# Linear-attention scores with both heads' masked keys as the stationary operand, and a later turn of x on odd tiles

**Trace summary.** One profiled execution on the slowest core, in us unless ns is written; L12 is line 12 of the kernel. 1 busy time (PEld: TensorE's weight loads), 2 busy tenths in 40 slices (PEclk: granted clock), 3 DMA queues, 4 the chain that ended last, 5 costly groups with the idle time before them and its releaser, 6 DMA issues.

```text
span 876.6 us, 32564 instructions
## 1 busy us (share of the span) xinstructions
PE 782.9 (89%) x13540; PEld 718.6 (82%) x13540; DVE 547.1 (62%) x1430; ACT 407.9 (47%) x977; POOL 397.6 (45%) x496
## 2 busy tenths in 40 slices
PE   8878898988998989998986999999999999999860
PEld 7777887888887878887875999899999999999860
DVE  3355756848677576776759636854565456654875
ACT  5445454545555554554633334643454344433471
POOL 3553266464564736656377562232332223234440
PEclk9999899999999999999988999999999999999995
DMA  6867344443444434543452533743236323417389
GB/s 198 262 204 229 109 116 139 124 115 104 123 138 124 119 99 124 152 119 101 111 182 60 167 74 50 198 119 52 30 87 168 71 44 96 118 23 200 96 226 319
DMA packets 106892, 113.73 MB, mean 130 GB/s; under 512 B 11166, under 2 KB 102596, under 8 KB 106768
## 3 DMA queue, kind: packets, MB, share of 16 engines
q1 hardware_dynamic: 91136, 94.27, 35.0%
q0 software_dynamic: 15360, 17.35, 11.0%
q10 hardware_dynamic: 272, 0.26, 0.1%
HBM read 51.91 MB, written 52.04 MB: 119 GB/s over the span
## 4 chain that ended last, share of the span: by engine, by line
PE 76%; ACT 6%; issue 6%; DVE 6%; DMA 5%; SPq 1%; POOL 1%; DVEq 0%; POOLq 0%; ACTq 0%
PE bS L1075 7%; PE bS L1007 6%; PE bS L1009 6%; PE bS L1008 6%; PE bQ L1009 5%; PE bQ L1007 5%; PE bQ L1008 5%; PE bV L1007 4%; PE bY L1007 3%; PE bY L1116 3%; PE bY L1008 3%; PE bY L1009 3%; PE bV L1009 3%; PE bV L1008 3%; PE bY L1104 3%
## 5 line engine op out<-in xcount | busy, mean ns | idle before, releaser
L655 POOL DMA_INDIRECT sums<-y,to x64 | 110.1, 1720 | 214.7 <-ACT y L871 166.4
L594 POOL DMA_INDIRECT slots<-x1g,idx_g x128 | 126.8, 991 | 34.6 <-issue 33.7
L1007 PE MATMUL bS<-inT_hi,w_lo 128*128 128x512 f32 (+1 forms) x320 | 112.9, 353 | 3.0 <-ACT hid L919 2.8
L1009 PE MATMUL bS<-inT_hi,w_hi 128*128 128x512 f32 (+1 forms) x320 | 111.6, 349 | 0.0
L1008 PE MATMUL bS<-inT_lo,w_hi 128*128 128x512 f32 (+1 forms) x320 | 111.6, 349 | 0.0
L1075 PE MATMUL bS<-q_exp,kT 32*64 32x64 f32 x4096 | 67.6, 233 | 28.0 <-issue 26.0
L863 ACT ACTIVATE hid<-bS 128x512 f32<-128x512 f32 x96 | 57.4, 598 | 71.7 <-PE bS L1009 71.7
L1389 DVE TENSOR_TENSOR s_sb<-bS,chunk_mask 128x1024 f32<-128x1024 f32 x64 | 77.8, 1215 | 17.2 <-PE bS L1075 17.0
L1075 PEld LDWEIGHTS bS<-q_exp,kT 32*64 32x64 f32 x4096 | 54.4, 131 | 36.6 <-issue 28.5
L1409 DVE TENSOR_TENSOR r<-bV,x_sb 128x264 f32<-128x264 f32 x64 | 27.5, 430 | 85.3 <-PE bV L1009 85.1
L1007 PE MATMUL bY<-w_hi,hid_lo 128*128 128x256 f32 x256 | 75.7, 296 | 1.1 <-DVE hid_lo L1612 1.0
(11 more groups left out here) (192 smaller groups left out, 2266.4 us busy)
## 6 DMA issues: line engine op xcount, KB each, us to landing
v_two<-v_own SPq DMA_DIRECT2D x256, 64.0 KB
slots<-rows SPq DMA_DIRECT2D x16, 544.0 KB, 5.2
x_sb<-in_L_attn_X SPq DMA_DIRECT2D x16, 512.0 KB, 4.4
w_raw<-in_L_ffn_wi SPq DMA_DIRECT2D x8, 1024.0 KB, 5.8
w_raw<-in_L_ffn_wo SPq DMA_DIRECT2D x8, 1024.0 KB, 5.7
sums<-x1g SPq DMA_DIRECT2D x16, 512.0 KB, 3.1
xin<-in_L_attn_X SPq DMA_DIRECT2D x15, 512.0 KB, 4.2
rows<-slots SPq DMA_DIRECT2D x14, 544.0 KB, 4.1
```

The costliest lines, as they stand in the source:

```text
L594: pool.indirect_dma_start(slots, bass.IndirectOffsetOnAxis(ap=idx_g[:, j:j + 1], axis=0), x1g[:, half * TPS + t, :], None, bounds_check=la ...
L655: pool.indirect_dma_start(sums, bass.IndirectOffsetOnAxis(ap=to[n % 2][:, j:j + 1], axis=0), y[n % 2][:, j, :], None, compute_op=ALU.add). ...
L1007: pe.matmul(o, w_lo, y_hi, start=first, stop=False)
L1009: return pe.matmul(o, w_hi, y_hi, start=False, stop=last)
```

**Old kernel.**

- median of 3 runs: 877.04 us (876.33 to 877.43)
- the profiled execution: 878.33 us, span 876.6 us
- granted TensorE clock, mean: 0.966
- PE busy: 782.9 us, 89%
- PE weight loads busy: 718.6 us, 82%
- VectorE busy: 547.1 us, 62%
- ScalarE busy: 407.9 us, 47%
- GpSimd busy: 397.6 us, 45%
- chain that ended last, PE's share: 76%
- score matmuls (L1075): 4096 passes, 67.6 us busy, 28.0 us idle before them

**Task.**

```python
# X: 16 x 512 x 256
Q = (X @ Wq).reshape(Bv, Lv, H, d)          # H = 16, d = 16
K = (X @ Wk).reshape(Bv, Lv, H, d)
V = (X @ Wv).reshape(Bv, Lv, H, d)
W = jnp.cumsum(jnp.einsum('blhd,blhe->blhde', K, V), axis=1)
Y = jnp.einsum('blhd,blhde->blhe', Q, W).reshape(Bv, Lv, Dv)
x = _layernorm(X + Y @ Wo)
# then: route to experts, gelu(x @ wi) @ wo per expert, combine, add, layernorm
```

**Change tried.** The scores take the keys, not the queries, as the operand with the other head's rows at zero: `k_exp` holds both heads' masked keys of a chunk side by side, 128 stationary columns, so one pass gives both heads' scores (32 passes a tile for 64). The expanded queries go; ScalarE evicts the turned keys twice, each with a mask as scale. On odd tiles TensorE turns the next pair's x behind the values' projection, not at the head of the slot, and ScalarE copies it out behind the values' eviction.

```diff
--- before.py
+++ after.py
@@ -199,8 +199,7 @@
         xin = [att.sb(f"xin{p}", [P, TPS, D]) for p in range(SPG)]
         xT_hi = [att.sb(f"xT_hi{i}", [P, KD, PAIR], F32R) for i in range(2)]
         xT_lo = [att.sb(f"xT_lo{i}", [P, KD, PAIR], F32R) for i in range(2)]
-        q_exp = att.sb("q_exp", [P, KD, 2, PAIR])
-        kT = att.sb("kT", [P, KD, P])
+        k_exp = att.sb("k_exp", [P, KD, CHUNKS, 2, CH])
         s_sb = [att.sb(f"s_sb{i}", [P, 4, KD * CHUNKS, CH]) for i in range(2)]
         cmask = att.sb("cmask", [P, P])
         chunk_mask = att.sb("chunk_mask", [P, CH])
@@ -730,9 +729,6 @@
 
         def q_out(pair, i):
             act.wait_ge(q_ps, pair + 1)
-            for j in range(2):
-                act.activation(q_exp[:, :, j, :], bQ[:, :].rearrange("p (h q) -> p h q", h=KD), ACT.Copy,
-                               scale=parity[:, j:j + 1])
             act.activation(qT[i][:, :, :].rearrange("p h q -> p (h q)"), bQ[:, :], ACT.Copy).then_inc(q_done, 1)
 
         def k_out(n, r):
@@ -752,7 +748,9 @@
 
         def kt_out(n):
             act.wait_ge(kt_ps, n + 1)
-            act.activation(kT[:, :, :].rearrange("p h k -> p (h k)"), bK[:, 0:D], ACT.Copy).then_inc(kt_done, 1)
+            for j in range(2):
+                act.activation(k_exp[:, :, :, j, :], bK[:, 0:D].rearrange("p (h c k) -> p h c k", h=KD, k=CH), ACT.Copy,
+                               scale=parity[:, j:j + 1]).then_inc(kt_done, 1)
 
         def kv_copy(s, t):
 
@@ -801,10 +799,10 @@
         kt_out(0)
         act.wait_ge(v_zero, 2)
         v_out(0, 0, 0)
-        x_hi(1, 1)
         act.wait_ge(wo_done, 1)
         act.activation(wo_hi[:, :, :], wo[:, :, :], ACT.Copy).then_inc(wo_hi_done, 1)
         v_out(1, 0, 1)
+        x_hi(1, 1)
         k_out(1, 1)
         kt_out(1)
         kv_copy(0, 0)
@@ -818,12 +816,12 @@
                     n = TPS * s + t
                     left = TPS * SPG - TPS * p - t if end else TPG
                     half = TPG // 2 * g + (TPS * p + t) // 2
-                    if left > 3 and t % 2 == 1:
-                        x_hi(half + 2, (t + 3) // 2 % 2)
                     if left > 2:
                         if t % 2 == 0:
                             k_out(n + 2, (t + 2) % TPS)
                         v_out(n + 2, p if t < 2 else 1 - p, (t + 2) % TPS)
+                        if left > 3 and t % 2 == 1:
+                            x_hi(half + 2, (t + 3) // 2 % 2)
                         if t % 2 == 1:
                             k_out(n + 2, (t + 2) % TPS)
                         if t % 2 == 0:
@@ -1034,7 +1032,7 @@
         def new_keys(n):
 
             if n > 0:
-                pe.wait_ge(kt_done, n)
+                pe.wait_ge(kt_done, 2 * n)
             i, at = n // 2 % 2, slice(n % 2 * P, (n % 2 + 1) * P)
             for k in range(KD):
                 ins = three(bK[:, 0:D], xT_hi[i][:, k, at], xT_lo[i][:, k, at], wk_hi[:, k, :], wk_lo[:, k, :],
@@ -1062,7 +1060,7 @@
         def scores(n):
 
 
-            pe.wait_ge(kt_done, n + 1)
+            pe.wait_ge(kt_done, 2 * n + 2)
             pe.wait_ge(q_done, n // 2 + 1)
             if n > 0:
                 pe.wait_ge(s_done, n)
@@ -1071,10 +1069,9 @@
                     at = n % 2 * P + c * CH
                     for i in range(4):
                         strip = slice(32 * i, 32 * i + 32)
-                        for j in range(2):
-                            ins = pe.matmul(bS_all[CH * j:CH * (j + 1), i, (CHUNKS * h + c) * CH:(CHUNKS * h + c + 1) * CH],
-                                            kT[strip, h, c * CH:(c + 1) * CH], q_exp[strip, h, j, at:at + CH],
-                                            start=True, stop=True)
+                        ins = pe.matmul(bS_all[:, i, (CHUNKS * h + c) * CH:(CHUNKS * h + c + 1) * CH],
+                                        k_exp[strip, h, c, :, :].rearrange("p j k -> p (j k)"),
+                                        qT[n // 2 % 2][strip, h, at:at + CH], start=True, stop=True)
             ins.then_inc(s_ps, 1)
 
         def keys_values(n):
@@ -1178,9 +1175,6 @@
 
         def slot(n):
 
-            if n + 3 < TILES and n % 2 == 1:
-                pe.wait_ge(q_done, (n + 3) // 2)
-                turn_x(n + 3)
             if n + 2 < TILES:
                 if n % 2 == 0:
                     pe.wait_ge(xlo, n // 2 + 2)
@@ -1191,6 +1185,9 @@
                     turn_keys(n + 2)
                 else:
                     new_values(n + 2)
+                    if n + 3 < TILES:
+                        pe.wait_ge(q_done, (n + 3) // 2)
+                        turn_x(n + 3)
                     if n % TPG == TPS + 1 and n > TPG:
                         pe.wait_ge(cum_read, n // TPG)
                     new_keys(n + 2)
@@ -1225,7 +1222,7 @@
                 past(n)
                 values(n)
             if n % TPG == TPS and n > TPG:
-                pe.wait_ge(kt_done, n + 3)
+                pe.wait_ge(kt_done, 2 * n + 6)
                 places(n // TPG - 1)
             if n + 2 < TILES:
                 scores(n + 2)
```

**Outcome.** Run time went down by 3.0%.

The changed kernel takes 848.24 us (median of 4 runs, 844.43 to 853.56) against 876.68 us for the kernel before in the same comparison: a ratio of 0.9695, 95% interval 0.9624 to 0.9766. A second comparison gave 0.9679 (0.9640 to 0.9718). The profiled execution took 844.43 us, span 842.7 us.

What follows compares the result with a forecast made beforehand. TensorE's in-order stream was taken to bound the attention tiles. Savings of 27 us (passes), 7 (eviction waits) and 7 (pauses), less 7 given back to VectorE's chain, made 34 us: 843 us, range 828 to 861.

Steps and rivals of the forecast that it cites:

- the largest term: Score burst of each tile: 32 wide passes at the old pace, 0.42 us instead of 0.84, saving 27 us.
- a term that was three times too small: Pauses inside the score burst, 24.3 us released by issue: half as many instructions shorten them by an estimated 7 us.
- a loss of 7 us that did not come: Slots where VectorE's norm and routing chain ends just ahead of the projection: a shorter PE slot gains little, 7 us back.
- The score passes would get cheaper: Score burst in PE's stream: 32 passes of 32x128 at 13 ns each, 27 us saved over 64 tiles.
- Half as many score instructions would shorten the pauses by 7 us.: Inside the score burst: 24.3 us of pauses released only by issue, shortened by an estimated 7 us.
- The waits for the values' eviction would go with the later turn of x, 7 us.: PE's waits in 26 odd slots, 8.8 us: mostly go, 7 us, as x is turned behind the values.
- VectorE's norm and routing chain would take back 7 us.: In one or two of eight slots, possibly others, the chain ends just ahead of the projection: 7 us given back.
- ScalarE's work would not end last.: ScalarE loses two query expansions, 1.27 us a pair, gains a 0.38 us eviction a tile; odd tiles' keys 0.4 us later.
- The strongest way to a slower kernel: Score burst: wide passes at twice the pace take the old 0.84 us, odd-tile copies add time: 881 us; chance slower 0.06.

**Why the prediction held in its total and missed in its main term.**

The forecast was 843 us in a range of 828 to 861; 848 us was measured, for 877 us before. The main cause of the gain is that PE's stream runs out of instructions less often: PE's pauses in the attention stage fell from 33.0 to 10.1 us. That the total came out right is luck: the largest term had the wrong sign, and a term that was three times too small, with a loss of 7 us that did not come, made up for it.

1. *The score passes would get cheaper: 32 passes at the old 13 ns, a saving of 27 us.* This step failed. A wide pass takes 31 ns, a narrow one 12 to 13, and the burst grew from about 0.85 to 1.05 us a tile: 13 us more, 40 us off this term. I had read the pace as one for each pass, from two kinds of narrow pass with nearly the same pace (score passes with 32 partitions and 64 stationary columns, 12 ns; value passes with 128 partitions and 32 stationary columns, 14 to 16 ns). For the score passes it follows the stationary columns and not the moving ones: with 128 stationary columns and half the moving ones, a load still took 30 ns. The Trainium skill, "TensorE: Matmul & The Clock Gate", section "LDWEIGHTS (loading the stationary operand)", says that a load takes its number of columns divided by 1.2, in ns, whatever the number of rows. By that page, as an estimate with the four row strips overlapping, a pass of 128 columns takes 107 / 4 = 27 ns and one of 64 columns 13 ns; the trace is near it, with 31 and 12 ns, the wide pass 4 ns above.

2. *Half as many score instructions would shorten the pauses by 7 us.* The direction was right, the size was not, and this is the main cause of the outcome. PE's stream ran out of instructions: 29 of the 30 longer pauses end 1.1 to 1.6 us after a 16 KB block of instructions has landed, and the same 29 lie exactly between two blocks of 256 instructions. All pauses of the attention stage fell from 33.0 to 10.1 us (11.8 us in a second profiled execution): 21 to 23 us for a forecast of 7. With the scores of the changed kernel cut back to 64 narrow passes it took 882 us, 1.002 of before, with pauses of 33 us in the score burst. And with 64 passes of another form added to each tile of the changed kernel, the pauses of the stage came to 55 us. All of the gain hangs on the number of passes, though the fewer passes take longer on the array. The clock was no term of the forecast. It was at half speed for 20.5 us of the stage before and 3.4 us after, which would be worth 8.5 us, but for 17.1 us in the second execution of the changed kernel, so no lasting gain by the clock is shown.

3. *The waits for the values' eviction would go with the later turn of x, 7 us.* In the changed kernel they did (8.8 us to none among PE's waits), and the change with and without the new order stands at 0.968 and 0.975 of before; that is near 6 us, in two comparisons whose intervals overlap, so the 7 us are likely and not shown. Without the fewer passes the term fails: with 64 passes the same reordering made the kernel 0.6% slower (885 us; 1.0018 to 1.0094), and the pauses in the score burst grew from 24.3 to 39.3 us. The prediction treated the two as independent, and they are not.

4. *VectorE's norm and routing chain would take back 7 us.* No sign of it: PE waited 3.1 us for yT_lo after the change and 2.4 us before. The stage kept PE as its bound, idle for 19.7 of 422.9 us.

5. *ScalarE's work would not end last.* So it was: the two key evictions take 0.84 us and end before the score burst starts, also on odd tiles.

6. *The strongest way to a slower kernel: a wide pass takes twice as long, "the instructions saved buy nothing", and 0.1 us a slot is added: 881 us.* (0.1 us in each of 64 slots is 6.4 us, which makes 883 us.) The first part came true, a wide pass took even 2.5 times as long. The second was wrong: the saved instructions bought everything.

The sum for the attention stage, from the profiles before and after: +13 (passes) - 23 (pauses) - 8.5 (clock) - 9 (eviction waits) = -27 us of the measured -31 us. With the second profiled execution of the changed kernel it is +13 - 21 - 2 - 9 = -19 us of -24.5 us. The remaining 4 to 6 us are not taken apart. The expert stage was 2.9 us shorter; its stretches at half clock were 31 us for 39, which accounts for about 4 us, and I lay no weight on a single execution there.

Two things stay open. Why the reordering alone is slower and not merely neutral was not isolated; the runs show only that the pauses grew by more than the waits shrank. And the dense burst of a tile (keys-times-values to scores) was 144 passes before, longer than one block of 128, and is 112 passes now. That fits the sharp difference, but burst lengths near 128 were not tried, and a burst of 144 passes that took longer (its score passes at 30 ns for 12) had less of the pauses, 12 us in the score burst for 33.

**What to carry to other kernels.**

Count the instructions of a dense burst as well as its busy time: idle time that only "issue" ends, in the middle of a burst, beside packets of the instruction queue that land about 1.4 us before the engine resumes, points to an engine out of instructions. Counting its records settles it: here the pauses stood at one and the same place modulo 256. Fewer and larger passes then pay even where each costs the array more, and removing another wait can lengthen the pauses instead of shortening the kernel. Price a small matmul by its stationary columns too: halving the number of passes by doubling those columns saves no array time where the load sets the pace (here 0.85 us a tile became 1.05).

**What the runs showed that I had not expected.**

- A stationary load of 32x128 float32 took 30 to 31 ns in a burst over four row strips, with 32 or 64 columns moving; one of 32x64 took 12 ns.
- PE resumed 1.1 to 1.6 us after the landing of its instruction block (29 of 30 pauses), and a block took 1.17 us on the queue on average. A block's packet started with only 157 instructions left ahead of it (median; 0 to 251). The longest pauses reached 2.5 us before the change and 3.3 us with extra passes.
- After a pause of 1.5 us the granted clock stood at 1.2 GHz for 3.4 us (188.9 to 192.3 us), and all 20.5 us at half speed in the attention stage before began within 2 us of the end of a pause of 1.5 us or more. It also fell where PE hardly paused: in the run with 64 wide passes of 32 moving columns it was at half speed for 58 us of a stage in which PE was busy 95% of the time.
- Taking away 8.8 us of waits by the new order alone made the kernel before 0.6% slower.
